# Graph layer in tiles of 128 nodes: one small VectorE operation moved to ScalarE, source spreading split, silu taken ahead, GpSimd's low part between its gathers

### What does this kernel compute?

```python
# x: [50000, 256] f32; row, col: 75000 edges; every node has itself as one edge
h = jnp.concatenate([x[row], x[col]], axis=-1)
msgs = jax.nn.silu(h @ W1.T + b1) @ W2.T + b2
agg = jax.ops.segment_sum(msgs, row, num_segments=n_nodes)
cnt = jax.ops.segment_sum(jnp.ones((row.shape[0], 1), x.dtype), row, num_segments=n_nodes)
agg = agg / (cnt + 1e-08)
gi = agg @ w_ih.T + b_ih
gh = x @ w_hh.T + b_hh
r = sigmoid(i_r + h_r); z = sigmoid(i_z + h_z); n = tanh(i_n + r * h_n)
x_new = (1.0 - z) * n + z * x
y = gamma * (x_new - mu) / jnp.sqrt(var + 1e-05) + beta
out = _layernorm(x + y)
```

### What was edited?

Four things. VectorE's `number` no longer writes the column of zeros and ones: ScalarE's `scale_sum` takes 258 columns in place of 256, so count times 1/(count + 1e-8) lands in that column. TensorE's spreading of the sources is split, its second half behind the low part of the sum, and its input gates wait for the mean's high part first and for the low part only ahead of the products that read it. ScalarE's list has `silu` ahead of `x_high` and `copy_sel_t`. GpSimd's list has `message_low` between the two gathers of a tile in place of behind them.

```diff
--- before.py
+++ after.py
@@ -921,11 +921,13 @@
                             last = nc.tensor.transpose(b_selt[:, r * P:(r + 1) * P], sel16[:, c % 3, r, :], ident16[:, :])
                         last.then_inc(S["xt_done"], 1)
 
-                    def split_product(bank, high, low, weight, a, z, first, last, put=False):
+                    def split_product(bank, high, low, weight, a, z, first, last, put=False, low_there=None):
 
 
                         n = 0
                         for left, right in ((high, weight[0]), (high, weight[1]), (low, weight[0])):
+                            if left is low and low_there:
+                                pe.wait_ge(*low_there)
                             for k in range(KC):
                                 mm = nc.tensor.matmul(bank, left(k), right[:, k, a:z], start=first and n == 0, stop=last and n == 5,
                                                       skip_group_check=put)
@@ -949,16 +951,20 @@
                         pe.wait_ge(S["n_put"], XS * u + (c + 1))
                         split_product(b_n[c % 2][:, D:2 * D], *x_parts(c), whh, 2 * D, 3 * D, False, True, True).then_inc(S["hn_done"], 1)
 
-                    def spread_sources(u, c):
+                    def spread_first(u, c):
 
                         pe.wait_ge(a_loaded[c % AS], 16 * (XS // AS) * u + 16 * (c // AS + 1))
                         pe.wait_ge(S["selt_copied"], XS * u + (c + 1))
                         if c >= 1:
                             pe.wait_ge(S["pre_ready"], XS * u + c)
-                        for r in range(FAST):
-                            nc.tensor.matmul(b_pre[:, r * D:(r + 1) * D], sel_t[:, c % 3, r * P:(r + 1) * P], part[:, c % AS, 0, :], start=True, stop=False)
-                            last = nc.tensor.matmul(b_pre[:, r * D:(r + 1) * D], sel_t[:, c % 3, r * P:(r + 1) * P], part[:, c % AS, 1, :], start=False, stop=True)
-                        last.then_inc(S["pre_done"], 1)
+                        spread(c, 0)
+
+                    def spread_second(u, c):
+                        spread(c, 1).then_inc(S["pre_done"], 1)
+
+                    def spread(c, r):
+                        nc.tensor.matmul(b_pre[:, r * D:(r + 1) * D], sel_t[:, c % 3, r * P:(r + 1) * P], part[:, c % AS, 0, :], start=True, stop=False)
+                        return nc.tensor.matmul(b_pre[:, r * D:(r + 1) * D], sel_t[:, c % 3, r * P:(r + 1) * P], part[:, c % AS, 1, :], start=False, stop=True)
 
                     def sum_high(u, c):
 
@@ -984,10 +990,11 @@
                         last.then_inc(S["mt_done"], 1)
 
                     def input_gates(u, c):
-                        pe.wait_ge(S["ml_done"], XS * u + (c + 1))
+                        pe.wait_ge(S["mh_done"], XS * u + (c + 1))
                         bias_rows = mh[:, c % 2, 2 * P:3 * P]
                         nc.tensor.matmul(b_rz[c % 2][:, :], bias_rows, gi_bias[:, 0:2 * D], start=False, stop=False)
-                        split_product(b_rz[c % 2][:, :], *mean_parts(c), wc, 0, 2 * D, False, True).then_inc(S["rz_done"], 1)
+                        split_product(b_rz[c % 2][:, :], *mean_parts(c), wc, 0, 2 * D, False, True,
+                                      low_there=(S["ml_done"], XS * u + (c + 1))).then_inc(S["rz_done"], 1)
                         nc.tensor.matmul(b_n[c % 2][:, 0:D], bias_rows, gi_bias[:, 2 * D:3 * D], start=False, stop=False, skip_group_check=True)
                         split_product(b_n[c % 2][:, 0:D], *mean_parts(c), wc, 2 * D, 3 * D, False, True, True).then_inc(S["n_done"], 1)
 
@@ -1003,10 +1010,10 @@
 
                     pe.wait_ge(rows_placed, 96)
                     with pe.If(rounds["PE"] <= FAST):
-                        run(pe, ((-1, transpose_mean), (0, hidden_gates), (-1, input_gates), (0, sum_high), (1, spread_sources), (0, sum_low),
+                        run(pe, ((-1, transpose_mean), (0, hidden_gates), (-1, input_gates), (0, sum_high), (1, spread_first), (0, sum_low), (1, spread_second),
                                  (0, hidden_candidate), (2, transposes)), -2, NT + 1)
                     with pe.Else():
-                        in_turn(pe, (transposes, spread_sources, hidden_gates, sum_high, sum_low, further,
+                        in_turn(pe, (transposes, spread_first, spread_second, hidden_gates, sum_high, sum_low, further,
                                      transpose_mean, hidden_candidate, input_gates), further)
 
                 @block.scalar
@@ -1067,7 +1074,9 @@
                     def scale_sum(u, c):
 
                         act.wait_ge(S["inv_done"], 2 * XS * u + (2 * c + 2))
-                        nc.scalar.activation(mean[:, c % 2, 0:D], b_sum[:, 0:D], ACT.Copy, scale=inv[:, 1, c % 2:c % 2 + 1]).then_inc(S["mean_ready"], 1)
+                        if c >= 2:
+                            act.wait_ge(S["mt_done"], XS * u + (c - 1))
+                        nc.scalar.activation(mean[:, c % 2, 0:D + 2], b_sum[:, 0:D + 2], ACT.Copy, scale=inv[:, 1, c % 2:c % 2 + 1]).then_inc(S["mean_ready"], 1)
 
                     def second_norm(u, c):
 
@@ -1085,7 +1094,7 @@
                         nc.scalar.activation(m_msg[:, :], m_pre[:, :], ACT.Silu).then_inc(S["m_silu_done"], 1)
 
                     with act.If(rounds["ACT"] <= FAST):
-                        run(act, ((-1, mean_high), (1, x_high), (1, copy_sel_t), (0, silu), (-5, second_norm), (2, widen_sel), (0, put_n), (-1, gates), (-1, candidate), (0, scale_sum)), -2, NT + 5)
+                        run(act, ((-1, mean_high), (0, silu), (1, x_high), (1, copy_sel_t), (-5, second_norm), (2, widen_sel), (0, put_n), (-1, gates), (-1, candidate), (0, scale_sum)), -2, NT + 5)
                     with act.Else():
                         in_turn(act, (widen_sel, put_n, x_high, copy_sel_t, silu, further, scale_sum, mean_high, gates, candidate,
                                       second_norm), further)
@@ -1160,9 +1169,6 @@
                     def number(u, c):
 
                         dve.wait_ge(S["sum_done"], XS * u + (c + 1))
-                        if c >= 2:
-                            dve.wait_ge(S["mt_done"], XS * u + (c - 1))
-                        nc.vector.tensor_scalar(mean[:, c % 2, 2 * P:2 * P + 2], b_sum[:, D:D + 2], 1.0, None, ALU.min)
                         nc.vector.tensor_scalar(inv[:, 0, c % 2:c % 2 + 1], b_sum[:, D:D + 1], 1e-8, None, ALU.add).then_inc(S["inv_done"], 1)
 
                     def inverse(u, c):
@@ -1267,10 +1273,16 @@
 
                         pool.wait_ge(S["slot_ready"], group_there(u, c))
 
-                    def gather(u, c):
-                        for r in range(FAST):
+                    def gather(u, c, rows=range(FAST)):
+                        for r in rows:
                             pool.indirect_dma_start(got[:, c % 3, r * D:(r + 1) * D], None, xb_rows,
                                                     bass.IndirectOffsetOnAxis(ap=slot[:, (c // GROUP) % 2, r, c % GROUP:c % GROUP + 1], axis=0)).then_inc(gathered[c % 3], 16)
+
+                    def gather_first(u, c):
+                        gather(u, c, (0,))
+
+                    def gather_second(u, c):
+                        gather(u, c, (1,))
 
                     def differ(u, c):
                         pool.wait_ge(S["cand_done"], XS * u + (c + 1))
@@ -1344,7 +1356,7 @@
                         nc.gpsimd.tensor_tensor(m_low[:, :], m_msg[:, :], m_high[:, 0:D].bitcast(F32), ALU.subtract).then_inc(S["m_low_done"], 1)
 
                     with pool.If(rounds["POOL"] <= FAST):
-                        run(pool, ((2, gather), (0, message_low), (3, slot_there), (-2, arguments), (-4, last_arguments),
+                        run(pool, ((2, gather_first), (0, message_low), (2, gather_second), (3, slot_there), (-2, arguments), (-4, last_arguments),
                                    (-2, roots), (-4, last_roots), (-1, differ), (4, fetch_slot)), -4, NT + 5)
                     with pool.Else():
                         in_turn(pool, (fetch_slot, slot_there, apart, gather, message_low, further, differ,
```

### Where does the old version spend its time?

How to read it: one execution, slowest core, us unless ns; L and a number is a source line. 1 busy time by engine, 2 the same in 40 slices (tenths; PEclk the granted TensorE clock), 3 DMA queues, 4 the chain that set the end, 5 groups by cost and what they waited for, 6 DMA issues and landing times.

```text
span 3455.9 us, 90607 instructions
## 1 busy us (share of the span) xinstructions
PE 3379.8 (98%) x22746; PEld 2976.2 (86%) x22747; DVE 3175.2 (92%) x10589; ACT 2407.3 (70%) x5982; POOL 2619.2 (76%) x3189
## 2 busy tenths in 40 slices
PE   6999999999899999999999999999999999999998
PEld 5888888888688888888888888888888888888887
DVE  5888888888599999999999999999999999999998
ACT  4666666666477777777777777777777777777776
POOL 3666666666588878888888788887888888888886
PEclk9999999999999999999999999999999999999999
DMA  5666666666444443434344444443444444444442
GB/s 173 235 241 240 237 233 238 240 239 234 162 121 123 123 123 120 126 120 126 120 126 120 125 120 125 120 125 121 123 123 121 125 122 124 122 124 122 124 121 86
DMA packets 271311, 517.70 MB, mean 150 GB/s; under 512 B 55334, under 2 KB 157766, under 8 KB 258856
## 3 DMA queue, kind: packets, MB, share of 16 engines
q1 hardware_dynamic: 214984, 414.38, 37.0%
q0 software_dynamic: 56288, 102.89, 10.0%
HBM read 311.44 MB, written 205.62 MB: 150 GB/s over the span
## 4 chain that ended last, share of the span: by engine, by line
PE 71%; issue 1%; DVE 1%; POOL 1%; ACT 0%; DMA 0%; SPq 0%; POOLq 0%; DVEq 0%; ACTq 0%
PE bank L930 47%; PE bank L983 6%; PE bank L975 3%; PE bank L970 3%; PE bank L960 3%; PE bank L959 3%; PE bank L989 3%; PE bank L919 2%; PE bank L991 1%; PE bank L921 1%; POOL sb_got L1272 0%; POOL sb_msg_l L1285 0%; DMA sb_part<-xa_rows 0%; POOL sb_rstd L1305 0%; DVE sb_o_sb L1196 0%
## 5 line engine op out<-in xcount | busy, mean ns | idle before, releaser
L1272 POOL DMA_INDIRECT sb_got<-xb_rows,sb_slot x782 | 794.4, 1016 | 195.8 <-issue 192.9
L630 POOL DMA_INDIRECT edge_table<-sb_pay,sb_index x586 | 575.3, 982 | 196.2 <-issue 189.2
L930 PE MATMUL bank<-sb_whh,sb_xh 128*128 128x512 f32 (+1 forms) x3128 | 711.5, 349 | 0.0
L930 PE MATMUL bank<-sb_wc,sb_mh 128*128 128x512 f32 (+1 forms) x3128 | 679.1, 339 | 0.0
L930 PEld LDWEIGHTS bank<-sb_wc,sb_mh 128*128 128x128 f32 x3128 | 507.3, 188 | 75.1
L1285 POOL TENSOR_TENSOR sb_msg_l<-sb_msg,sb_msg_h 128x512 fp32r<-128x512 f32 x391 | 536.1, 1371 | 37.4 <-ACT sb_msg L1034 25.6
L930 PEld LDWEIGHTS bank<-sb_whh,sb_xh 128*128 128x128 f32 x3128 | 478.5, 189 | 35.8
L1065 ACT ACTIVATE sb_cand<-sb_cand_in 128x256 f32<-128x256 f32 x391 | 164.3, 420 | 378.8 <-DVE sb_cand_in L1134 378.8
L930 PE MATMUL bank<-sb_whh,sb_xl 128*128 128x512 f32 (+1 forms) x1564 | 403.3, 339 | 0.0
L930 PE MATMUL bank<-sb_wc,sb_ml 128*128 128x512 f32 (+1 forms) x1564 | 401.7, 338 | 0.0
L1279 POOL TENSOR_TENSOR sb_diff<-sb_xs,sb_cand 128x256 f32<-128x256 f32 x391 | 284.7, 728 | 131.0 <-ACT sb_cand L1065 131.0
(11 more groups left out here) (149 smaller groups left out, 9338.8 us busy)
## 6 DMA issues: line engine op xcount, KB each, us to landing
sb_part<-xa_rows SPq DMA_DIRECT2D x390, 256.0 KB, 3.1
xa_rows<-sb_parts SPq DMA_DIRECT2D x97, 1024.0 KB
sb_xs<-in_x_dram SPq DMA_DIRECT2D x390, 128.0 KB, 2.0
out_dram<-sb_out_sb SPq DMA_DIRECT2D x390, 128.0 KB, 2.3
sb_x<-in_x_dram SPq DMA_DIRECT2D x97, 512.0 KB
xb_rows<-sb_rows SPq DMA_DIRECT2D x97, 512.0 KB, 2.7
sb_got<-xb_rows,sb_slot POOLq DMA_INDIRECT x782, 3.6
edge_table<-sb_pay,sb_index POOLq DMA_INDIRECT x586
```

Source lines behind the costliest of these rows:

```text
L630: pool.indirect_dma_start(table, bass.IndirectOffsetOnAxis(ap=index[:, c % 2, n:n + 1], axis=0), pay[:, c % 2, n:n + 1], None, bounds_chec ...
L930: mm = nc.tensor.matmul(bank, left(k), right[:, k, a:z], start=first and n == 0, stop=last and n == 5, skip_group_check=put)
L1272: pool.indirect_dma_start(got[:, c % 3, r * D:(r + 1) * D], None, xb_rows, bass.IndirectOffsetOnAxis(ap=slot[:, (c // GROUP) % 2, r, c % G ...
```

### What were the times without the change?

| | |
|---|---|
| median of 3 executions | 3469.62 us (3468.83 to 3478.26) |
| profiled execution: its own time, its span | 3457.55 us, 3455.9 us |
| granted clock of TensorE | 0.996 |
| busy share of the span: PE, PEld, DVE, ACT, POOL | 98%, 86%, 92%, 70%, 76% |
| chain that ended last | 71% PE, 1% each of issue, DVE and POOL |
| between 2000 and 3000 us: ACT L1065 waiting for DVE L1134 | 150.3 us in 156 waits |
| same stretch: ACT L1018 waiting for PE L983 | 103.3 us in 156 waits |
| same stretch: POOL L1279 waiting for ACT L1065 | 50.6 us in 155 waits |

### What happened to the run time?

Slower: a run takes 7.3% more time than it did.

| | before | after |
|---|---|---|
| median of 3 executions | 3469.62 us | 3726.58 us (3725.54 to 3727.65) |
| ratio, 95% interval | | 1.0731 (1.0709 to 1.0752) |
| span of the profiled execution | 3455.9 us | 3723.8 us |
| busy share: PE, DVE, ACT, POOL | 98%, 92%, 70%, 76% | 91%, 93%, 66%, 70% |
| granted clock of TensorE | 0.996 | 0.996 |

What follows compares the result with a forecast made beforehand. The prediction took a ring through VectorE, ScalarE and TensorE to set the second stage's tile length, with TensorE nearly full. Growth of 0.13 us over 391 tiles, 50 us less a little, gave 3517 us, within 3440 to 3532.

Steps and rivals of the forecast that it cites:

- GpSimd's low part comes earlier but waits for silu; what it pushes back has room.: GpSimd's list: the low part moves earlier but waits for silu; the candidate's difference, pushed back, has room; no time added.
- The first operation of the divisor, 0.08 us a tile, 31 us.: VectorE's divisor: removing its first operation alone would shorten each of 391 tiles by up to 0.08 us, about 31 us.
- Silu waits for VectorE's sum, so the ring grows by 0.13 us a tile.: ScalarE's list: silu starts at about 2510.00, after VectorE's sum, so the gates end at 2513.49 in place of 2513.36.
- the ring: Second stage: waits through VectorE's divisor, ScalarE's scaling, TensorE's transposes and ScalarE's gates set a tile's length; grows 0.13 us.
- The rival that was named: Slack between gates and VectorE's use absorbs silu's wait, giving about 3440 us; faster by over 0.3% was given 0.21.

### Why was the prediction wrong?

The prediction said 3517 us, slower by 1.4%; measured were 3726.58 us, slower by 7.3%. The direction came out right for another reason than the forecast's.

**The main cause** is that silu, taken ahead, gives its full result earlier in the tile: 0.07 us before VectorE's selection (two comparisons, one after the other) starts, where it had come 0.21 us behind that start. GpSimd's making of the messages' low part, which waits for this result, then goes ahead of the selection's second comparison, which doesn't end until GpSimd is done. The two comparisons took 1.33 us together in place of 0.39, ending 0.05 us behind GpSimd's operation. From the selection's start to the next operation's it was 0.95 us more, of which 0.70 us stayed in the tile after other gaps in VectorE's list had shrunk: 391 x 0.70 = 274 us, against 257 us measured. It is shown by one wait added to the changed kernel, which holds the low part back until VectorE has made the new state: with both new orders in place the comparisons took 0.38 us together, and the kernel 3423.66 us in place of 3726.58. That wait also freed the residual, a second held operation, so a second pair was run in which the residual stays held: with silu ahead and GpSimd's list as before, the same wait took the kernel from 3743.73 to 3531.15 us. Without the wait, that kernel's tiles with a held selection took 7.40 us and those without 6.66 us.

**"GpSimd's low part comes earlier but waits for silu; what it pushes back has room."** This is the step that failed: it put the low part's new time at nothing. It looked only at who waits for a semaphore. It left out that GpSimd's and VectorE's operations can hold each other with no semaphore between them. The profile before showed the sign: the residual, which reads two tensors of 256 columns from SBUF, took 0.86 us beside GpSimd's difference, where other operations of 256 columns took 0.42 to 0.48. With the difference starting 0.38 us behind the residual it took 0.48 (with silu put back).

**Which operations are held.** Held on VectorE were the selection (16 bit, SBUF to SBUF), the new state (1.31 us in place of 0.41 when the selection was moved away and it met the low part in its stead) and the residual (up to 1.01 us in place of 0.48). It goes the other way where VectorE is first: in two tiles of three before, the low part met a new state that had just started, and took 1.48 us in place of 1.19, the new state its usual 0.42. Not held beside the same low part were operations with one operand in PSUM and the statistics with a single input, at 0.41 and 0.48 us. The Trainium skill, SBUF — State Buffer, "Who interferes with whom", says that VectorE and GpSimd share one pair of SBUF ports, held exclusively for a whole instruction, and names two kinds of VectorE instruction that take it: those with two SBUF inputs, against a GpSimd instruction that reads SBUF, and `copy`, `cast` or `tensor_scalar` in a two-port mode. The traces agree: 1.31 us for the new state and 1.01 us for the residual, which have two SBUF inputs, and 1.33 us for the selection, a `tensor_scalar`, whose mode no trace shows. The runs moved operations in time and didn't change an operand, so the ports as the reason are the page's word; that two such operations side by side cost the time is measured.

**Which of the two orders did it.** Silu's place. With silu put back behind x's high part the kernel took 3423.07 us, silu's result coming 0.20 us behind the selection's start again; with GpSimd's list put back instead, 3743.73 us, as two tiles of three still had their selection held. With both put back it took 3429.66 us. What separates the held selections from the free ones in these runs is whether silu's result was there before the selection started; how the engines settle who goes first is not shown.

**"The first operation of the divisor, 0.08 us a tile, 31 us."** Right in size, as far as the runs can tell: with both lists in the old order and all else changed the kernel took 3429.66 us against 3466.08 us of before in the same runs, 36 us less. The time came out of TensorE's wait for the scaled mean: from the start of the transposes ahead of the mean's to the start of the mean's own it was 0.26 us a tile on average before and 0.18 after this edit. But the split spreading and the later wait for the low part came with it and were not tried by themselves, so the agreement with 31 us may be partly luck.

**"Silu waits for VectorE's sum, so the ring grows by 0.13 us a tile."** The ring is the round of waits from VectorE's divisor through ScalarE's scaling, TensorE's transposes and ScalarE's list to the gates, which VectorE needs for its next divisor. It is real, but did not set this time. ScalarE's wait was there (0.23 us), yet VectorE came to the gates' result with no idle time, for it was late by its own held operations; with the selection moved ahead the gates were ready 0.57 us before VectorE took them, and the kernel was as slow (3724.86 us). With no hold on the selection and the gathers together the ring did set the time: 3531.15 us, against 3517 forecast. But with the low part between the gathers and no hold at all, ScalarE had no wait ahead of silu and the kernel took 3423.66 us: GpSimd then comes later to its difference, the residual passes ahead of it in 0.48 us, and the sum is ready in time. So this term, too, was no fixed price of the order; it hung on whether the residual was held. Nor does a held residual cost anything by itself: with both lists in the old order it took 0.99 us on average, and the kernel 3429.66 us.

**The rival that was named** (the wait is absorbed, about 3440 us) was right that this wait need not set the time, and blind to the same hold.

### What carries over to other kernels?

Where VectorE and GpSimd both read SBUF, list which of their operations can hold each other, and when a change moves one, or moves what it waits for, look at what it will stand beside, not only at who waits for it. An operation far longer than its like, without idle time before it, that ends just behind one of GpSimd's, is likely a held one. Moving it away may only pass the hold to its neighbour, as it did here (3724.86 us with the selection moved ahead). Ask too whether the held engine sets the pace: with both lists in the old order the residual was held for 0.5 us in each tile, and the kernel took 3429.66 us, 7 us above the one with silu alone put back, where the residual was free. An added wait that steers GpSimd's operation to a stretch where VectorE reads PSUM can be worth more than the waits it costs: 303 us here.

### What was not expected of the hardware?

The page before and after shows a held operation as busy time of VectorE: 93% busy after, though it had an operation less, and the comparisons' mean rose from 247 to 699 ns. The chain of waits gives a hint, with 24% under "issue" in a chain of VectorE: in the tile at 2507 us, 0.71 us of it stands between the selection and the new state. Over 391 tiles that would be 278 us, an estimate, and about a third of that share. A held operation that had all its work still to do ended further behind GpSimd's than the comparison's 0.05 us: the new state 0.28 us behind the low part, the residual 0.28 us behind the difference.
